# Cross attention on stacked operands of 50 partitions, with the row of ones written by DMA

**Trace summary.** One profiled execution on the slowest core, in us unless ns is written; L12 is line 12 of the kernel. 1 busy time (PEld: TensorE's weight loads), 2 busy tenths in 40 slices (PEclk: granted clock), 3 DMA queues, 4 the chain that ended last, 5 costly groups with the idle time before them and its releaser, 6 DMA issues. The chain is left out here.

```text
span 1909.1 us, 32164 instructions
## 1 busy us (share of the span) xinstructions
PE 1525.6 (80%) x10264; PEld 1264.3 (66%) x10264; DVE 1230.9 (64%) x3126; ACT 953.1 (50%) x2372; POOL 669.7 (35%) x566
## 2 busy tenths in 40 slices
PE   6889999999983599999679999997711478988881
PEld 5677888888872255554479999985510358777771
DVE  4556656556654777776566666655699577766664
ACT  5666666676662277777623333324443354333331
POOL 3545665665661111110020000002245006766661
PEclk9999999999996699999889999997955559999995
DMA  3110000000001622331000000001000139999995
GB/s 121 56 47 32 1 1 1 1 1 1 1 1 55 210 71 69 76 78 27 1 1 1 0 0 0 0 1 45 1 0 0 65 116 289 302 294 290 276 268 148
DMA packets 64100, 140.88 MB, mean 74 GB/s; under 512 B 7152, under 2 KB 44160, under 8 KB 61664
## 3 DMA queue, kind: packets, MB, share of 16 engines
q1 hardware_dynamic: 48368, 117.69, 18.9%
q0 software_dynamic: 15168, 21.37, 5.6%
q10 hardware_dynamic: 432, 0.20, 0.0%
HBM read 112.73 MB, written 25.97 MB: 73 GB/s over the span
## 5 line engine op out<-in xcount | busy, mean ns | idle before, releaser
L297 POOL TENSOR_TENSOR all_ctx<-all_ctx,A_sin 128x512 f32<-128x512 f32 x128 | 165.3, 1292 | 234.1 <-ACT all_ctx L327 234.1
L835 DVE TENSOR_REDUCE B_negmax<-bank 128x2 f32<-128x512 f32 x256 | 165.5, 688 | 58.7 <-PE bank L757 56.2
L684 ACT ACTIVATE B_pr<-bank 128x512 f32<-128x512 f32 x256 | 147.9, 602 | 69.2 <-PE bank L748 67.1
L1869 PE MATMUL bank<-F_xT,F_w 128*128 128x128 f32 x1264 | 162.0, 283 | 8.8 <-DMA F_w<-in_m_wb 8.6
L991 ACT ACTIVATE all_ctx<-bank 128x176 f32<-128x176 f32 (+2 forms) x176 | 58.2, 331 | 214.2 <-PE bank L182 205.5
L326 ACT COPY all_ctx<-bank 64x512 f32<-64x512 f32 x128 | 74.7, 584 | 179.5 <-DVE A_qT L490 176.4
L1869 PEld LDWEIGHTS bank<-F_xT,F_w 128*128 128x128 f32 x1264 | 152.8, 198 | 14.2 <-DMA F_w<-in_m_wb 13.4
L1706 POOL DMA_INDIRECT acc<-all_ctx,F_index x79 | 126.1, 1596 | 72.1 <-ACT all_ctx L1780 29.1
L180 PE MATMUL bank<-C_up_hi,C_xT_hi 128*128 128x352 f32 (+2 forms) x352 | 124.0, 352 | 13.0 <-POOL C_down_lo L962 10.3
L757 PE MATMUL bank<-B_KS,B_QS 128*128 128x256 bf16 x512 | 104.8, 290 | 36.1 <-DVE B_negmax L835 21.4
L181 PE MATMUL bank<-C_up_lo,C_xT_hi 128*128 128x352 f32 (+2 forms) x352 | 120.0, 341 | 0.0
(11 more groups left out here) (333 smaller groups left out, 4598.0 us busy)
## 6 DMA issues: line engine op xcount, KB each, us to landing
F_w<-in_m_wb SPq DMA_DIRECT2D x79, 770.0 KB, 6.5
spread<-B_part SPq DMA_DIRECT2D x16, 384.0 KB, 2.8
BC_up<-in_f_up SPq DMA_DIRECT2D x1, 4224.0 KB, 17.0
all_ctx<-in_wqk SPq DMA_DIRECT2D x16, 256.0 KB, 3.3
B_KS<-spread SPq DMA_DIRECT2D x16, 192.0 KB
B_QS<-spread SPq DMA_DIRECT2D x16, 192.0 KB
BC_down<-in_f_down SPq DMA_DIRECT2D x1, 2176.0 KB, 21.9
rows<-F_t SPq DMA_DIRECT2D x1, 2176.0 KB, 8.2
```

What stands on the lines that cost most here:

```text
L297: nc.gpsimd.tensor_tensor(to, to, sin[:, None, :].to_broadcast([P, BG, P]), ALU.mult).then_inc(turned[i], 1)
L684: nc.scalar.activation(pr[h % (2 * HB)][:], s_ps[h % 2][:], ACT.Exp).then_inc(p_ready, 1)
L835: nc.vector.tensor_reduce(negmax[:, :, g], m_ps[g % 2][:], AX.X, ALU.max, negate=True).then_inc(max_ready, 1)
L1869: m = nc.tensor.matmul(up_ps[i % 2 * IC + ic][:, h * T:(h + 1) * T], w1[:, c, ic, h], xT[i % 2][:, c], start=(c == 0), stop=(c == KC - 1))
```

**Old kernel.**

- median of 3 runs: 1909.96 us (1905.35 to 1915.94)
- profiled execution: 1910.87 us, span 1909.1 us
- PE / PEld / DVE / ACT / POOL busy over the span: 80% / 66% / 64% / 50% / 35%
- cross attention: from 593.7 us to about 920 us
- first product of the maxima (L757); first of the scores (L748): 612.8 us; 662.7 us
- 720 to 760 us: PE, DVE, ACT busy; granted clock: 38.45, 30.68, 30.48 of 40 us; 1.00
- 600 to 636 us: granted clock: 0.50
- L860, KS set to 1: 4 times: 3.472 us each
- L859, QS set to 0: 4 times: 1.765 us each
- BC_up, 4224 KB, issued at 629.20 us: 17.0 us to landing
- BC_down, 2176 KB, issued at 629.67 us: 21.9 us to landing

**Reference program.**

```python
q = _split_heads(jnp.einsum('bsf,of->bso', q_in, Wq) + bq)
k = _split_heads(jnp.einsum('bsf,of->bso', k_in, Wk) + bk)
v = _split_heads(jnp.einsum('bsf,of->bso', v_in, Wv) + bv)
scale = 1.0 / jnp.sqrt(jnp.float32(NUM_FEATURES))
scores = jnp.einsum('bhqd,bhkd->bhqk', q, k) * scale
attn = jax.nn.softmax(scores, axis=-1)
out = jnp.einsum('bhqk,bhkd->bhqd', attn, v)
...
x = _layernorm(x + _L0_xattn_ref(x, ctx_2048, ctx_2048, ...), axis=-1)
```

**Change tried.** QS and KS get 50 partitions in place of 128, so that the products contract over 50 rows. The clearing on VectorE and its semaphores are gone. A tile of ones, set on GpSimd, is written into rows 48 and 49 of the four KS buffers by four DMAs that SyncE issues first in the stage; TensorE waits for them once.

```diff
--- before.py
+++ after.py
@@ -529,6 +529,7 @@
     RUNS = ((0, 3, 0), (3, 2, 1), (5, 1, 2))
     SHIFT = FD * 6
     NPAR = 2
+    ROWS = SHIFT + NPAR
     VW = 32
     SCALE = float(1.0 / np.sqrt(P))
     N_STACK = 2 * len(RUNS)
@@ -544,9 +545,10 @@
     rest = room.sb("rest", [P, 2, D])
     part = room.sb("part", [P, 3, 2, D], BF16)
     cin = [room.sb(f"cin{j}", [P, D]) for j in range(2)]
-    QS = [room.sb(f"QS{j}", [P, H, D], BF16) for j in range(R)]
-    KS = [room.sb(f"KS{j}", [P, H, D], BF16) for j in range(R)]
+    QS = [room.sb(f"QS{j}", [ROWS, H, D], BF16) for j in range(R)]
+    KS = [room.sb(f"KS{j}", [ROWS, H, D], BF16) for j in range(R)]
     zero = room.sb("zero", [NPAR, D], BF16)
+    one = room.sb("one", [NPAR, D], BF16)
     V = [room.sb(f"V{j}", [P, KC, H, VW]) for j in range(R)]
     negmax = room.sb("negmax", [P, KC, H])
     high = room.sb("high", [P, KC, H], BF16)
@@ -566,9 +568,8 @@
     o_ps = [room.ps([P, KC, D]) for j in range(2)]
 
     cin_ready, next_loaded, early_loaded = room.sems("cin_ready next_loaded early_loaded")
-    zero_ready, v_cleared, parts_out, zeroed, stacked, shifted = room.sems(
-        "zero_ready v_cleared parts_out zeroed stacked shifted")
-    cleared = [room.sem(f"cleared{j}") for j in range(R)]
+    zero_ready, one_ready, ones_out, v_cleared, parts_out, zeroed, stacked, shifted = room.sems(
+        "zero_ready one_ready ones_out v_cleared parts_out zeroed stacked shifted")
     qk_made, qk_taken, v_made, v_ready = room.sems("qk_made qk_taken v_made v_ready")
     bq_ready, part0, part1, part2, rest0 = room.sems("bq_ready part0 part1 part2 rest0")
     m_made, max_ready = room.sems("m_made max_ready")
@@ -603,8 +604,6 @@
                              part[:].rearrange("p k i s -> p (k i) s")).then_inc(parts_out, 16)
                 if not isinstance(b, int) or b > 0:
                     sp.wait_ge(m_made, (b - 1) * H + 1)
-                if isinstance(b, int) and b < R:
-                    sp.wait_ge(cleared[b], 1)
                 sp.dma_start(QS[j][SHIFT:SHIFT + NPAR], zero[:, None, :].to_broadcast([NPAR, H, D])).then_inc(zeroed, 16)
                 sp.wait_ge(parts_out, 16 * (b + 1))
                 src = spread[j].rearrange("(k i) (d h) s -> i d k (h s)", i=2, d=FD)
@@ -623,6 +622,9 @@
                 if exists(r + 2):
                     stack(r + 2, (j + 2) % R)
 
+            sp.wait_ge(one_ready, 1)
+            for n in range(R):
+                sp.dma_start(KS[n][SHIFT:ROWS], one[:, None, :].to_broadcast([NPAR, H, D])).then_inc(ones_out, 16)
             sp.wait_ge(zero_ready, 1)
             stack(0, 0)
             stack(1, 1)
@@ -635,6 +637,7 @@
 
         @block.gpsimd
         def _(pool):
+            nc.gpsimd.memset(one[:], 1.0).then_inc(one_ready, 1)
             nc.gpsimd.memset(zero[:], 0.0).then_inc(zero_ready, 1)
 
             def split(b):
@@ -810,6 +813,7 @@
             project_qk(0)
             pe.wait_ge(qk_taken, 1)
             project_qk(1)
+            pe.wait_ge(ones_out, 16 * R)
             rounds(pe, work)
 
         @block.vector
@@ -842,8 +846,6 @@
                                                        X[:, bass.ds((r - 3) * D, D)], ALU.add,
                                                        ALU.add).then_inc(norm.row_ready, 1)
                         norm.put(dve, r - 3)
-                    if isinstance(r, int) and r == 0 and g in (0, 5, 10):
-                        clear(g // 5 + 1)
                 if exists(r):
                     dve.wait_ge(max_ready, (r + 1) * H)
                     reached(dve, pair_turned, r)
@@ -853,13 +855,6 @@
                     nc.vector.tensor_tensor(pair[:, :, 1], negmax[:], high[:],
                                             ALU.subtract).then_inc(pair_ready, 1)
 
-            def clear(n):
-
-
-                nc.vector.memset(QS[n][:].rearrange("p h s -> p (h s)").bitcast(F32), 0.0)
-                nc.vector.memset(KS[n][:], 1.0).then_inc(cleared[n], 1)
-
-            clear(0)
             rounds(dve, work)
             norm.vector_part(dve)
 
```

**Outcome.** New time over old: 1.0185, so slower.

The changed kernel takes 1941.98 us (median of 4 runs, 1940.44 to 1953.89) against 1910.13 us for the kernel before: a ratio of 1.0185, 95% interval 1.0155 to 1.0215. It is 32 us slower, and 41 us above the forecast.

A forecast was written before the change was run, and what follows sets the result against it. The prediction took TensorE to set the pace mid-stage and SyncE, held by the second clearing, to delay the first full round; 8.9 us earlier there gave 1910 - 9 = 1901 us, between 1892 and 1913.

The forecast's parts named there:

- The start: Start of the stage: without the second clearing, batch 1's stack follows its parts, moving queue and first full round 8.9 us ahead.
- The transfers of ones: Start of the stage: the four transfers go out before 600 us, while SyncE waits for the first parts.
- The change removes no product there: Middle of the cross attention, 720 to 760 us: TensorE, busy 38.45 of 40 us, keeps all its products.
- the strongest way to a slower kernel: Rounds: TensorE pays at changes between 50- and 128-row products; ten more a round at 0.08 us, 14 rounds, cost 11 us.
- the unlikely case: Whole kernel: slower by over 0.5%, given a chance of 0.15.
- The range up to 1913 us: Whole kernel: predicted time 1901 us, between 1892 and 1913.
- the 1923 us named for twice the price: Whole kernel: time if each change of array shape costs twice 0.08 us; 1912 at the single price.
- the full clock of the middle rounds: Middle of the cross attention: TensorE sets the pace, busy 38.45 of 40 us at the full clock from 720 to 760 us.

**Why the prediction was wrong.**

The main cause of the 32 us is the height of the operands: 50 rows, in products that stand between others over 128 rows. With the clearing on VectorE kept but moved to the start, and the products at 128 rows, the kernel took 1901.2 us; with 72 rows there 1902.4, with 64 rows 1934.3. With the 50 rows of the change, whose ones come by DMA, it took 1942.0. Taking the clearing out of the way was a gain of about 7 us; the narrow products cost 33 us at 64 rows, and the change loses about 40 against the 128-row kernel.

- The start. The forecast said that SyncE, held up by the second clearing, kept the next weights and the first shift waiting, and that the stage would start its full rounds 8.9 us earlier. Measured: 8.6 us from the first product of k to the first product of the scores. The mechanism held, but that the size came so close is in part luck. The queue moved ahead by 6.9 us (first transfer of batch 1's stack 26.65 us after the first product of k before, 19.74 after), as it now waits for its parts to land; most of the rest came from the longer load of weights, which landed after 19.7 us instead of 21.9. In six kernels with the clearing moved to the start, the gain was 6.7 to 7.2 us in the four where this load took 21.3 to 21.7 us, and 8.8 and 8.4 in the two where it took 20.0 and 20.5. The transfers of ones were out of the way before the first stack, as forecast.
- "The change removes no product there", and so the rounds keep their pace: this is the step that failed. The count of products and their 0.22 us for a pair stayed, but the pace did not. A round took 17.73 us at the full clock against 16.51. Five times a round TensorE leaves the narrow products for 128-row ones that it used to reach without a gap, and each excursion costs about 0.24 us: 0.09 to 0.10 us up to its first product, and 0.10 to 0.20 us more until the products behind it. Over the 14 rounds that have both products this is about 14 x 1.22 = 17 us, an estimate from the rounds at the full clock.
- The gaps were named as the strongest way to a slower kernel, but as the unlikely case, and at 11 us (0.08 us for each of ten changes, read from the step into other products, those with V): the size was short, as a change costs about 0.12 us. The range up to 1913 us did not hold it even alone: 1901 + 17 = 1918 us, still below the 1923 us named for twice the price.
- The clock was left out altogether; the forecast took the full clock of the middle rounds for granted. Behind its first product of the scores the stage lost 40.7 us, and the clock is left with the other 40.7 - 17, about 24 us. The granted clock stood at 0.50 for 22 us after that product, with TensorE busy 21.84 of 22 us, where it had come up after 5.4 us before; it fell in four of the rounds after 690 us, for about 1.6 us each (19.3 against 17.73 us); and it was at 0.50 from 926 us to the stage's end at about 954. In ten rounds of the middle, where both parts can be counted, the sum closes: 182.1 us against 165.2, and 10 x 1.22 us of gaps with three falls of 1.6 us make 17.0 of these 16.9 us. The rest of the clock's part is by subtraction, from stretches ahead of and behind them that hold 56 us at half clock against 5 before. With 72 rows the rounds after 690 us show 1.00, with 64 rows 0.97 and the first 21 us at 0.50 throughout.
- That the clock goes with the narrow products and not with the gaps was shown by two kernels. With 50 rows for the maxima of every second head, a quarter of all products and 16 changes of shape a round, each round took 17.50 us at a clock of 1.00. With 50 rows for both products of half of the heads and few changes, rounds took 16.70 us but fell to half clock in three cases, and the first 22 us had 0.71 (0.83 in the other kernel, 0.91 with 128 rows).
- The Trainium skill, "TensorEngine Tiling (Array Packing)", Key Properties, says that a change of tiling mode drains TensorE. The gaps in the traces fit this: 0.31 and 0.30 us from a 50- and a 64-row pair to a 128-row product, 0.22 from one of 72 or 128 rows. That products of 64 rows or fewer put the array into another mode is inferred from this step; no trace names the mode.
- The Trainium skill, "TensorE: Matmul & The Clock Gate", Part 1, has the granted clock follow how busy TensorE is. Here busy time alone does not tell the level: in two kernels that differ only in these rows, 21.56 of 22 us busy went with 0.50 under 64 rows and 20.91 of 22 with 0.91 under 128. The measurement decides: what the products were, narrow or not, made the difference.

What stays open: whether the clock follows the rows in use or the shape of the array, as 72 rows (0.80 in the first 22 us, one execution) lie between; why the last rounds stayed longer at the full clock with 64 rows than with 50, as these two kernels also differ in how the rows of ones are set; and why the load of weights landed sooner.

**What to carry to other kernels.**

Fewer contracted rows did not make a product shorter here (0.22 us for a pair with 50 rows as with 128), and rows of zeros can make the kernel faster: 72 rows against 64 was worth 32 us. Before operands are cut to 64 rows or fewer, look at what runs between them on TensorE: count the changes of shape, and ask whether the stage needs the full clock. When a change has two parts, one that frees an engine and one that alters the products, price them apart: here the first was worth about 7 us and the second cost 33 to 40.

**What the runs showed that was not expected.**

- Under products of 50 or 64 rows TensorE was busy almost without a break (21.84 and 21.56 of 22 us) and the granted clock stayed at 1.2 GHz for 22 and 21 us; at 128 rows it was at 2.4 GHz after 5.4 and 3.5 us in two kernels.
- In the rounds from 690 to 890 us every fall of the clock begins within 0.6 us of the end of a short wait of TensorE (0.5 to 0.7 us, ahead of the transposes), in all four kernels that have falls; the kernels with 128 rows, with 72 rows and with the even maxima narrow have such a wait in every round and no fall.
- The price of a change of shape depends on where it stands: with 50 rows for the maxima alone, 32 changes in a round cost 2.5 us and not 3.2 (32 x 0.10, the gap between two neighbours), probably as some fell into waits for VectorE.
- 64 rows and 72 rows, 8 rows apart, take 1934.3 and 1902.4 us.
